# Graph network with routed expert layers: one stage for norm and gates, routing by a scan and PSUM sums, answers weighed on TensorE, and the small graph's sums by eight blocks

**Profile.** How to read it: one execution, slowest core, us unless ns; L and a number is a source line. 1 busy time by engine, 2 the same in 40 slices (tenths; PEclk the granted TensorE clock), 3 DMA queues, 4 the chain that set the end, 5 groups by cost and what they waited for, 6 DMA issues and landing times. The chain is left out here.

```text
span 6381.0 us, 66728 instructions
## 1 busy us (share of the span) xinstructions
PE 4424.5 (69%) x16548; PEld 3077.0 (48%) x16548; DVE 3521.1 (55%) x7894; ACT 2392.3 (37%) x5169; POOL 3168.9 (50%) x3095
## 2 busy tenths in 40 slices
PE   6799856647826886555485776998886774666573
PEld 3466544436725664212264444776665662333362
DVE  3444456655446777599546895226776216555412
ACT  4688633311213333554332112223332124776220
POOL 3477777724564776055401662005773234776145
PEclk9899977759967776699886998997776896777797
DMA  5333353326635555144410221005564454665164
GB/s 174 105 115 116 101 109 105 104 51 189 196 94 153 160 161 119 28 138 132 114 32 20 46 47 29 15 3 146 164 165 105 140 151 144 210 211 156 43 180 131
DMA packets 541023, 733.59 MB, mean 115 GB/s; under 512 B 189810, under 2 KB 398113, under 8 KB 537472
## 3 DMA queue, kind: packets, MB, share of 16 engines
q1 hardware_dynamic: 375426, 380.79, 21.3%
q0 software_dynamic: 165328, 349.81, 20.1%
HBM read 592.83 MB, written 140.36 MB: 115 GB/s over the span
## 5 line engine op out<-in xcount | busy, mean ns | idle before, releaser
L593 PE MATMUL ps<-msg,same 128*125 128x256 f32 (+2 forms) x3328 | 1287.7, 540 | 597.6 <-DMA msg<-rel_rows,src_rel 227.4
L593 PEld LDWEIGHTS ps<-msg,same 128*125 128x125 f32 x3328 | 771.2, 256 | 964.0 <-DVE msg L706 270.7
L569 POOL DMA_INDIRECT msg<-d_gat,src_i x832 | 791.1, 951 | 273.5 <-issue 178.8
L482 POOL DMA_INDIRECT rec<-rec,slot_i x391 | 423.2, 1082 | 198.1 <-issue 118.4
L569 POOL DMA_INDIRECT msg<-d_lin,src_i x416 | 393.4, 946 | 196.7 <-issue 99.3
L569 POOL DMA_INDIRECT msg<-rel_rows,src_rel x416 | 397.6, 956 | 142.7 <-issue 79.5
L1250 ACT ACTIVATE hid<-ps_h,b 128x250 f32<-128x250 f32 x348 | 163.2, 469 | 735.7 <-PE ps_h L1215 735.7
L639 ACT ACTIVATE off<-ramp_r,minus_lo 128x125 f32<-128x125 f32 x1248 | 390.6, 384 | 10.8 <-PEq L58 10.8
L645 ACT ACTIVATE same<-off 128x500 f32<-128x500 f32 x208 | 129.0, 620 | 679.1 <-PE ps L593 679.0
L424 PE MATMUL ps_f<-w,hs 128*128 128x256 f32 x1568 | 366.7, 387 | 3.0 <-DVE hs L462 3.0
L1215 PE MATMUL ps_h<-xT,w 128*128 128x250 f32 x1392 | 321.9, 385 | 55.0 <-DMA b<-in_L_ffn_b 29.9
(11 more groups left out here) (574 smaller groups left out, 9273.7 us busy)
## 6 DMA issues: line engine op xcount, KB each, us to landing
lo_rows<-lo_r SPq DMA_DIRECT2D x208, 256.0 KB
fil<-rec SPq DMA_DIRECT2D x104, 512.0 KB
rows<-bc_d SPq DMA_DIRECT2D x96, 447.0 KB
w<-in_L_ffn_w SPq DMA_DIRECT2D x80, 512.0 KB
w<-in_L_ffn_w SPq DMA_DIRECT2D x32, 1024.0 KB
rel_rows<-row SPq DMA_DIRECT2D x25, 896.0 KB
answered<-y POOLq DMA_DIRECT2D x86, 224.0 KB
lo_rows<-ffn_lo_r SPq DMA_DIRECT2D x64, 250.0 KB
```

The source lines that it names most:

```text
L482: nc.gpsimd.indirect_dma_start(k.rec, bass.IndirectOffsetOnAxis(slot_i[0:rows, c:c + 1], 0), rec[0:rows, g % R, j, :], None).then_inc(sent ...
L569: nc.gpsimd.indirect_dma_start(msg[:, g % R, j, :], None, table, bass.IndirectOffsetOnAxis(idx[:, n:n + 1], 0)).then_inc(msg_in[g % R], 16)
L593: nc.tensor.matmul(ps[:, j, 0:width], same[:, g % 2, j, :], msg[:, g % R, j, 0:width], start=True, stop=True).then_inc(mm, 1)
```

**Old kernel.**

| what | value |
|---|---|
| time, median of 3 runs | 6390.67 us (6389.94 to 6397.32) |
| time of the profiled execution | 6382.73 us, span 6381.0 us |
| mean granted TensorE clock | 0.818 of full speed |
| busy PE, DVE, ACT, POOL | 4424.5, 3521.1, 2392.3, 3168.9 us |
| small graph: first to last spread | 3485.6 to about 3897 us of the span |
| first expert layer: norm to the answers' gathers | 1332.3 to 1814.4 us, the gathers and sums until after 1900 us |
| last expert layer: norm to token lists, experts, answers | from 5947, 6045 and 6290 us, to the end |

**Reference program.**

```python
def _layernorm(x, axis=-1, eps=1e-05):
    m = jnp.mean(x, axis=axis, keepdims=True)
    v = jnp.var(x, axis=axis, keepdims=True)
    return (x - m) / jnp.sqrt(v + eps)
...
    # first expert layer, on _layernorm(x): 16 experts, two chosen
    gate_logits = x @ gate_w + gate_b
    topk_vals, topk_idx = jax.lax.top_k(gate_logits, K)
    topk_w = jax.nn.softmax(topk_vals, axis=-1)
    h = jax.nn.relu(jnp.einsum('bsd,ehf->bsef', x, w1) + b1)
    expert_out = jnp.einsum('bsef,efh->bseh', h, w2) + b2
    sel = jnp.take_along_axis(expert_out, topk_idx[:, :, :, None], axis=2)
    moe = jnp.sum(topk_w[..., None] * sel, axis=2)
    y = x + moe
    ...
    return (y - mu) / jnp.sqrt(var + EPS) * gamma + beta
...
    # small graph, before the gates of the fourth layer's experts
    e = jax.nn.leaky_relu(a_src[src] + a_dst[dst], negative_slope=0.2)
    e_max = jax.ops.segment_max(e, dst, num_segments=M)
    ee = jnp.exp(e - e_max[dst])
    denom = jax.ops.segment_sum(ee, dst, num_segments=M)
    alpha = ee / (denom[dst] + 1e-16)
    msg = h[src] * alpha[:, :, None]
    agg = jax.ops.segment_sum(msg, dst, num_segments=M)
```

**Change tried.**

`front` takes the place of `normalise_all` and `gates`: it normalises in five groups of five tiles, turns and multiplies a tile while later ones are normalised, and stores the normalised rows a group at a time; the router's hidden layer goes tile by tile. `route` sums over tiles by one scan and adds the two parts in PSUM by two matmuls, counts blocks by a division and rounding in place of 13 comparisons, and leaves one of its wide products to ScalarE. `fetch_pairs` adds a row and its two weighed answers by three matmuls, two of them with diagonal weights made by ScalarE, and ScalarE copies the sum out; the layer with one choice keeps `fetch_rows`. In the first expert layer the vector beta is added to x, and the keys for sorting are loaded, during `block_experts`. `small_edge_sums` goes by groups of eight blocks with all loops unrolled, four buffers for gathered rows, indices read where they lie, both one-hot matrices of width 125 made on ScalarE (by Abs and Relu), and the weights of group g made ahead of the spreads of group g - 1. Lines of the old body that fall away are mostly left out here.

```diff
+def front(k, rows, cols, tokens_d, n_exp, w, bias, mode, choice, router=None, also=()):
...
+    STEP = 5
+    GROUPS = NT // STEP
...
+                turn(0)
+                turn(1)
+                pe.wait_ge(w_in, loads)
+                for t in range(NT):
+                    if t + 2 < NT:
+                        turn(t + 2)
+                    if router:
+                        hidden(t)
+                        if t:
+                            logits(t - 1)
+                    else:
+                        logits(t)
...
+                measure(0)
+                for g in range(GROUPS):
+                    if g + 1 < GROUPS:
+                        measure(g + 1)
+                    scale(g)
+                dve.wait_ge(ramps, 1)
+                dve.wait_ge(w_in, loads)
+                dve.wait_ge(mm, NT)
...
+                flat = lambda a: a[:].rearrange("p e t -> p (e t)")
+                nc.tensor.matmul(ps_pre[:, 0:NT * L], tri[:], flat(total), start=True, stop=False)
+                pe.wait_ge(summed, 2)
+                nc.tensor.matmul(ps_tot[:, 0:L], k.ones[0:P, 0:P], upto[:, :, NT - 1], start=True, stop=True).then_inc(mm, 1)
+                pe.wait_ge(summed, 3)
+                nc.tensor.matmul(ps_pre[:, 0:NT * L], k.ones[0:P, 0:P], flat(earlier), start=False, stop=True).then_inc(mm, 1)
                 for q in range(chosen):
                     pe.wait_ge(marked, q + 1)
+                    pe.wait_ge(places, q + 1)
...
+            @block.scalar
+            def _(act):
+                for q in range(chosen):
+                    act.wait_ge(halved, q + 1)
+                    nc.scalar.activation(who[:, q, :, 1, :], at_half[:, q, :, :], ACT.Copy, scale=k.ramp_p1[0:P, :]).then_inc(places, 1)
...
+                    nc.vector.tensor_copy(total[:], by_exp(oh[:, 0, :, :])).then_inc(summed, 1)
                 c.step(nc.vector.memset(ones[:], 1.0))
+                dve.wait_ge(made, 7)
+                dve.wait_ge(summed, 1)
+                flat = lambda a: a[:].rearrange("p e t -> p (e t)")
+                nc.vector.tensor_tensor_scan(flat(upto), flat(mask), flat(total), 0.0, ALU.mult, ALU.add).then_inc(summed, 1)
+                dve.wait_ge(summed, 2)
+                nc.vector.tensor_tensor(earlier[:], upto[:], total[:], ALU.subtract).then_inc(summed, 1)
                 dve.wait_ge(mm, 1)
...
+                c.link(nc.vector.tensor_scalar(cnt[:], ps_tot[:, 0:L], float(capacity or N), None, ALU.min))
+                c.link(nc.vector.tensor_scalar(quot[:], cnt[:], BR - 0.5, 1.0 / BR, ALU.add, ALU.mult))
+                c.link(nc.vector.tensor_copy(n_i[:], quot[:]))
+                c.link(nc.vector.tensor_copy(nb[:], n_i[:]))
+                c.link(nc.vector.tensor_tensor(quot[:], nb[:], quot[:], ALU.is_gt))
+                c.link(nc.vector.tensor_tensor(nb[:], nb[:], quot[:], ALU.subtract))
                 c.link(nc.vector.tensor_tensor_scan(end[:], ones[:], nb[:], 0.0, ALU.mult, ALU.add))
                 c.link(nc.vector.tensor_tensor(start[:], end[:], nb[:], ALU.subtract))
                 c.link(nc.vector.tensor_scalar(start[:], start[:], float(BR), None, ALU.mult))
...
+                dve.wait_ge(mm, 2)
+                before = ps_pre[:, 0:NT * L].rearrange("p (e t) -> p t e", t=NT)
...
+                    c.link(nc.vector.tensor_tensor(at_half[:, q, :, :], half[:].unsqueeze(2).to_broadcast([P, NT, HB]), ramp_h[:].unsqueeze(1).to_broadcast([P, NT, HB]), ALU.is_equal))
+                    dve.sem_inc(halved, 1)
+                    nc.vector.tensor_tensor(who[:, q, :, 0, :], at_half[:, q, :, :], k.ramp_t[0:P, :].unsqueeze(2).to_broadcast([P, NT, HB]), ALU.mult).then_inc(marked, 1)
...
+def fetch_pairs(k, table, slot_i, wt, rows, norm=None, out=None):
...
+                for n in range(2 * NT):
+                    t, q = n // 2, n % 2
+                    if n >= RING:
+                        pool.wait_ge(mm, (n - RING) // 2 + 1)
+                    nc.gpsimd.indirect_dma_start(got[:, n % RING, :], None, table, bass.IndirectOffsetOnAxis(slot_i[:, q, t:t + 1], 0)).then_inc(got_in[n % RING], 16)
...
+                for t in range(NT):
+                    if t >= 4:
+                        pe.wait_ge(summed, t - 3)
+                    nc.tensor.matmul(ps[:, t % 4, 0:D], k.ident[0:P, 0:P], base[:, t, :], start=True, stop=False)
+                    pe.wait_ge(diags, 2 * t + 2)
+                    for q in range(2):
+                        n = 2 * t + q
+                        pe.wait_ge(got_in[n % RING], 16 * (n // RING + 1))
+                        ins = nc.tensor.matmul(ps[:, t % 4, 0:D], diag[:, t % 2, q, :], got[:, n % RING, :], start=False, stop=q == 1)
+                    ins.then_inc(mm, 1)
...
+                def weights(t):
+                    if t >= 2:
+                        act.wait_ge(mm, t - 1)
+                    for q in range(2):
+                        nc.scalar.activation(diag[:, t % 2, q, :], k.ident[0:P, 0:P], ACT.Copy, scale=wt[:, q, t:t + 1]).then_inc(diags, 1)
...
+                for t in range(NT):
+                    act.wait_ge(mm, t + 1)
+                    nc.scalar.activation(base[:, t, :], ps[:, t % 4, 0:D], ACT.Copy).then_inc(summed, 1)
+                    if t + 2 < NT:
+                        weights(t + 2)
+                    if norm and t % STEP == 1 and t > STEP:
+                        normal(t // STEP - 1)
...
+                for g in range(GROUPS):
+                    measure(g)
+                    if g:
+                        add(g - 1)
+                add(GROUPS - 1)
...
+def block_experts(k, table, token_i, result, block_i, x, blocks, sort=False, shift=None):
...
-                if sort:
-                    sp.dma_start(keys[:], k.keys_d.partition_broadcast(P)).then_inc(keys_in, 16)
...
+                if sort:
+                    act.wait_ge(h_mm, 1)
+                    act.dma_start(keys[:], k.keys_d.partition_broadcast(P)).then_inc(keys_in, 16)
+                    act.dma_start(shift_sb[:], shift.partition_broadcast(P)).then_inc(keys_in, 16)
...
+                        at = slice(5 * (n - NT - 4), 5 * (n - NT - 3))
+                        if 0 <= at.start < NT:
+                            c.step(nc.vector.tensor_tensor(k.x[:, at, :], k.x[:, at, :], shift_sb[:].unsqueeze(1).to_broadcast([P, 5, D]), ALU.add))
...
 def small_edge_sums(k, table, tgt, top, agg, src_c, dst_c):
...
+    Q, GT, J, R = 128, 256, 8, 4
...
+                for g in range(LG):
+                    if g >= 2:
+                        sp.wait_ge(far_done, g - 1)
+                    sp.dma_start(lo_rows[:, g % 2, :], k.ffn_lo_r[g * J * Q:(g + 1) * J * Q].partition_broadcast(P)).then_inc(row_in[g % 2], 16)
...
+                for g in range(LG):
+                    if g >= R:
+                        pool.wait_ge(scaled, g - R + 1)
+                    for j in range(J):
+                        n = g * J + j
+                        nc.gpsimd.indirect_dma_start(msg[:, g % R, j, :], None, table, bass.IndirectOffsetOnAxis(idx[:, n:n + 1], 0)).then_inc(msg_in[g % R], 16)
...
+                def targets(g):
+                    pe.wait_ge(pick_done, g + 1)
+                    if g >= 2:
+                        pe.wait_ge(picked_done, 2 * (g - 1))
+                    for j in range(J):
+                        at = j % 4 * HT
+                        ins = nc.tensor.matmul(ps_s[:, g % 2, j // 4, at:at + HT], pick[:, g % 2, j * Q:(j + 1) * Q], tgt[:].rearrange("p h t -> p (h t)"), start=True, stop=True)
+                    ins.then_inc(sc_mm, 1)
+
+                def sums(g):
+                    pe.wait_ge(lo_done, g + 1)
+                    for j in range(J):
+                        pe.wait_ge(ready, g * J + j + 1)
+                        nc.tensor.matmul(ps[:, 0:NT * W], oh_lo[:, g % 2, j, :], spread[:, g % 2, j, :], start=False, stop=False).then_inc(mm, 1)
...
+                for g in range(LG):
+                    if g + 2 < LG:
+                        targets(g + 2)
+                    sums(g)
...
+                def picks(g):
+                    act.wait_ge(row_in[g % 2], 16 * (g // 2 + 1))
+                    if g:
+                        act.wait_ge(pick_done, g)
+                    nc.scalar.activation(far[:], lo_rows[:, g % 2, :], ACT.Abs, bias=minus_p[0:P, :]).then_inc(far_done, 1)
+                    act.wait_ge(far_done, g + 1)
+                    if g >= 2:
+                        act.wait_ge(sc_mm, g - 1)
+                    nc.scalar.activation(pick[:, g % 2, :], far[:], ACT.Relu, scale=-1.0, bias=1.0).then_inc(pick_done, 1)
+
+                def places(g):
+                    if g:
+                        act.wait_ge(lo_done, g)
+                    for j in range(J):
+                        n = g * J + j
+                        ins = nc.scalar.activation(off[:, j, :], r125[:], ACT.Abs, bias=minus_lo[:, n:n + 1])
+                    ins.then_inc(off_done, 1)
```

(141 more changed lines are left out.)

319 lines of the change are left out of this document (230 added, 89 removed).

**Outcome.** The edit saved 2.2% of the run time.

The changed kernel took 6249.53 us (median, 6242.7 to 6260.43) against 6392.16 us for the kernel before on the same chip: a ratio of 0.9777, 95% interval 0.976 to 0.9794, so it is faster by some 143 us. The profiled execution spans 6247.8 us, at a mean granted TensorE clock of 0.826. The profiled execution of the kernel before took 6382.73 us, 9.4 us under the median, so the two traces lie 133.2 us apart and not 143.

What follows compares the result with a forecast made beforehand. The small graph was taken as bound by GpSimd's gathers at 325 us, TensorE and VectorE close behind, so 338 us. Gains of 75 + 25 + 27 + 10 + 3 = 140 us off 6391 gave 6251 us, range 6200 to 6300 us.

Steps and rivals of the forecast that it cites:

- the small graph: Small graph's sums: with the gathers' wait gone the stage takes 338 us against 414 us, a gain of 75 us.
- norm, gates and routing: Expert layers: 25 us in all from logits coming earlier, and 27 us in all from routing at 9 us a layer.
- the fetching of answers: First expert layer: the 6.83 us beta addition, begun after 15.18 us of waiting, goes; 10 us gained, gathers still pacing.
- price of 1.27 us a gather: Small graph: (256.1 + 61.8) / 250 of work and issue per gather, so 256 gathers take 325 us.
- The 13 us that were added: Small graph: stage taken as 338 us over 325 us of gathers, as three engines near one limit never overlap wholly.
- TensorE, put at 328 us: Small graph: TensorE's 263.7 + 64.0 us put it close behind the gathers.
- VectorE, put at 290 us: Small graph: freed of two one-hot matrices, with 156.7 us of spreads as main work, VectorE comes to some 290 us.
- The step that failed: Small graph: gathers wait 86.1 us for indices behind VectorE; four buffers and no copied indices should remove that.
- earlier logits: Logits 10 to 15 us earlier in the first and second expert layers, hardly in the last; 25 us in all.
- the routing term: Routing: 5.18 us of additions, most of 2.69 us of comparisons and some copies go; 9 us a layer, 27 us.
- Keys loaded behind the first weights: Loading the sorting keys behind the first weights gains 3 us.
- The way to a slower kernel: Small graph: hand-offs serialize, TensorE's clock halves, its 328 us become up to 650 us; about 6490 us; slower chance 0.03.

**Why the prediction came out near, and what was wrong in it.**

The forecast was 6251 us and the kernel took 6249.53, but the nearness is in good part luck. Between the two traces the small graph gained 10.6 us more than forecast (85.6 against 75), norm, gates and routing 13.0 more (65.0 against 52), the fetching of answers 3.8 more (13.8 against 10). The first layer's experts lost 15.7 us where 3 were to be gained, and the last layer's lost 10.0 where nothing was forecast. These errors cancel to 1.3 us.

**The main cause of the outcome.** The new sums of the small graph, put alone into the kernel before, gained 87 us of the 143 us (6311.45 against 6398.92 us), and the stage fell from 432.6 to 347.0 us. The forecast gave 75 us for it, 338 us in place of 412 to 414. From the first gather to the last addition the stage took 420.7 us before and 339.1 us after, so it is mostly the old length that was put too low; ahead of the first gather another 4.0 us fell away (11.9 to 7.9 us). That the gathers set the new pace held: in the new trace they run from 3454.7 to 3773.4 us without a wait, 1.25 us apart, and with half of them left out the stage fell by a further 49.3 us, to TensorE's pace. The forecast's price of 1.27 us a gather came near by two errors. It was (256.1 + 61.8) / 250, that is 1.02 us of work and 0.25 us of issue; the new gathers have 0.94 and 0.30 us. The 13 us that were added because three engines never overlap wholly were no loss of pace either: 320 us of gathers are followed by 19.4 us from the last gather's end to the last addition. TensorE, put at 328 us, was busy 290.2 us (225.4 + 64.8) at a granted clock of 0.98 to 1.00, and VectorE, put at 290 us without a sum, 265.5 us.

**The step that failed: why the wait was there.** The forecast said that the gathers waited 86.1 us for indices copied by VectorE, and that four buffers and uncopied indices would remove it. Freeing exactly these in the kernel before shortened the stage by only 9.7 us: the gathers then waited 65.4 us for free buffers, behind a VectorE that was 92% busy. Leaving out the two wide one-hot matrices on VectorE and keeping the gathers tied made the stage 14.3 us longer. Both together shortened it by 71.1 us. Two loops had nearly one length, VectorE's turn of 6.3 us and the loop from index copy through four gathers back to VectorE. The length of the second stands in no row; it follows from these three runs. The change pays because it shortens both, the second by buffers and the first by moving the one-hot matrices to ScalarE. The changed kernel's 347.0 us lie a further 14.5 us below the 361.5 us of both parts in turns of four. There the change also halves the number of groups and keeps the gathers short. In the run with both parts a gather took 1033 ns on average, in the changed kernel 944 ns, or 23 us less over 256 gathers: those that began during VectorE's spreads were lengthened (the last section has the rows), and neither the forecast nor the description of the change counts this. No run separates the two.

**Terms that were too small.** Norm, gates and routing were put at 25 us for earlier logits and 27 us for routing, over three layers. The traces show 21.5, 18.1 and 25.4 us by layer, 65.0 in all. From the logits to the token lists they gained 11.1, 7.3 and 9.0 us, 27.4 in all, so the routing term held. From the norm to the logits they gained 10.4, 10.9 and 16.4 us, 37.7 in all, and the miss is the last layer: the forecast held that its router, done tile by tile, would gain hardly anything there. It fell from 45.3 us (5947.01 to 5992.34) to 28.9 us (5830.38 to 5859.33). In the new trace the router's matmuls begin at 5837.02 us, while rows are still being normalised until 5851.87 us. The old ones began at 5972.19 us, 6.1 us after the last row, and for 5.15 us TensorE waited for the router's weights:

```profile
5972.19 2.04 PE L828 MATMUL ps_r<-cols,rw 128*128 128x500 f32 x2 [5.15 <-DMA rw<-in_L_ffn_router_w]
```

Fetching the first layer's answers gained 12.6 us where 10 were expected; the last layer's fetch gained 1.2 us, as its gathers set the pace in both kernels.

**A term with the wrong sign.** Keys loaded behind the first weights were put at a gain of 3 us, and moving the additions of beta and the sort order's writes within the first layer's experts at no cost; that stage lost 15.7 us. The trace splits it. The first block's output came 12.2 us sooner after the token lists (21.9 us, 1408.28 to 1430.16, in place of 34.1 us). Between the second and third block 7.2 us were lost (18.95 us in place of 11.78): TensorE waited 8.27 us for a block's biases (2.10 before), and the load of the keys, 1525.9 KB, was issued ahead of that, at 1423.73 us. That the keys hold the biases up is likely but not tested. The last eight blocks took 89.4 us in place of 71.6 us. The sort order's writes start at block 31 in place of 27 and go three to a block in place of two, and they fill GpSimd's queue ahead of the gathers of rows; with two a block the same eight blocks took 75.7 us. The remaining 3 us are spread over the other blocks.

**What stays open.** The last layer's experts took 268.2 us in place of 258.2 us with no change to their code. Four other kernels with the old expert layers showed 262.3 to 265.0 us for that stretch, and two others with the new ones 265.9 and 269.9 us, so a few microseconds may be the change's and the rest is spread between executions. Whether the earlier sort-order writes save time in the kernel as a whole is not settled: with two a block the ratio is 0.9757 (0.974 to 0.9773), with three 0.9777 (0.976 to 0.9794), and the intervals overlap.

**The way to a slower kernel** that the forecast named, a stage whose engines serialize and TensorE at its half level, didn't come: the granted clock in the new stage was 0.98 to 1.00, after 0.91 to 0.93. Its time of 6490 us was also added up wrongly: it lays 650 - 412 us on top of 6251 us, which already holds the stage's gain; with 650 in place of 338 us it would be 6563 us.

**What to carry to other kernels.**

When an engine's idle time is put down to a wait for a second engine, and that second engine is itself nine tenths busy, neither removing the wait nor removing the work need pay alone: look for two loops of one length, and price the stage by what paces it once both are shorter. A piece of work that is moved "off the path" into another stage lands on some queue there; count that queue's own turn (here two gathers, two stores and three writes, 9.7 us against 8.9 us a block) before calling it free. Taking work out of a loop that waits on another can even cost time: leaving out 1.35 us of a 6.3 us turn made this kernel 15 us slower, in part perhaps through TensorE's clock.

**What the runs showed of the hardware.**

A gather's row ends before its data can be used. The last of the small graph's gathers (kernel after):

```profile
3773.43 0.94 POOL L2781 DMA_INDIRECT msg<-d_small,idx  x1 [0.30 <-issue]
...
3775.76 0.19 DVE L2875 TENSOR_TENSOR e<-msg,s_dst 128x32 f32<-128x32 f32 x1 [1.58 <-DMA msg<-d_small,idx]
```

The gather's row ends at 3774.37 us, and VectorE, waiting for it, starts at 3775.76 us, 1.39 us later. The Trainium skill says in Perfetto Trace Analysis, DMA Instruction — SWDGE (GPSIMD), that the profiler ends such an instruction when its descriptors are written and not when the data has moved; the trace agrees. This hidden part belongs to the gathers' loop, and a sum of busy times leaves it out.

In the kernel before, a gather that begins during VectorE's spreads takes longer; in the changed kernel it doesn't. One difference is that both inputs of a spread, `oh_hi` and `msg`, lay in SBUF, and now the second, `weighed`, lies in PSUM. The kernel before, then the changed one:

```profile
3605.16 0.94 POOL L2475 DMA_INDIRECT msg<-d_small,gi  x1 [0.30 <-issue]
3605.56 2.45 DVE L2579 TENSOR_TENSOR spread<-oh_hi,msg 128x500 f32<-128x500 f32 x4
3606.41 1.24 POOL L2475 DMA_INDIRECT msg<-d_small,gi  x1 [0.30 <-issue]
```

```profile
3646.81 4.77 DVE L2890 TENSOR_TENSOR spread<-oh_hi,weighed 128x500 f32<-128x500 f32 x8
3647.33 0.94 POOL L2781 DMA_INDIRECT msg<-d_small,idx  x1 [0.30 <-issue]
3648.58 0.94 POOL L2781 DMA_INDIRECT msg<-d_small,idx  x1 [0.30 <-issue]
```

In the kernel before 62 of the 256 gathers begin during a spread, and they take 1.27 us on average (1.21 to 1.47), the others 0.94 us. In the changed kernel 118 begin during a spread and take 0.94 to 0.95 us. No run changes only where the rows lie, so that this is the reason is not shown.

With the one-hot matrices left out and the gathers tied, TensorE worked in shorter bursts and its granted clock fell: 0.57 in the 6 us from 3600 us, after an idle time of 3.17 us, where eight matmul passes took 6.33 us, then 0.86, and 1.00 from 3612 to 3624 us. With the gathers freed as well it was 1.00 from 3500 to 3780 us.

```profile
3602.14 6.33 PE L2500 MATMUL ps<-spread,oh_lo 128*125 128x500 f32 x8 [3.17 <-DVE spread L2582]
```

The Trainium skill describes this in TensorE: Matmul & The Clock Gate, What's actually happening, as a gate that passes half of the 2.4 GHz pulses until activity releases it. By that, the lost clock is a result of the waits, and the rows agree. How much of the 15 us by which less work came out slower is the clock's, these runs don't separate.
